# Moving strip work from VectorE to ScalarE, and one load ahead of another

### What is the reference?

```python
x = x + _L0_conv_ref(_gn(x), L0_conv_kernel, L0_conv_bias)   # the change acts here
x = x + _L1_conv_ref(_gn(x), L1_conv_W)                      # similarity of all tokens, squared
x = x + _L2_conv_ref(_gn(x), L2_conv_W)
x = x + _L3_conv_ref(_gn(x), L3_conv_W_in, ...)              # gated short convolution
...
def _L0_conv_ref(x, kernel, bias):
    context, center = jnp.split(x, 2, axis=-1)
    ...
    out = lax.conv_general_dilated(ctx_pad, ctx_k, window_strides=(1, 1), padding='VALID', ...)
    return out + jnp.einsum('bhwc,cf->bhwf', center, cen_k) + bias
```

### What does the change do?

For the last two chunks ScalarE normalises the edge pieces as well as the inner ones, and VectorE and TensorE's wait for it leave those chunks out. The load of `placed` is issued directly behind the constants, ahead of the first part of the strips and no longer behind it. The warming products behind the first statistics are six and no longer eight (`WARM_PRODUCTS[0]` holds those before the means and those behind them).

```diff
--- before.py
+++ after.py
@@ -106,7 +106,7 @@
 START_WARM = 13
 STRIPS_SHARED = 2
 PLACED_WIDTHS = (3 * C, LAYERS * HC, 1)
-WARM_PRODUCTS = ((0, 8), (10, 3), (6, 8), (10, 12))
+WARM_PRODUCTS = ((0, 6), (10, 3), (6, 8), (10, 12))
 OWN = 4
 PIECE = QT // OWN
 
@@ -296,11 +296,10 @@
             for n in range(CHUNKS):
                 sp.dma_start(X[:, chunk(n)], x[n]).then_inc(x_loaded[n], 16)
             sp.dma_start(consts[:], constants).then_inc(consts_loaded, 16)
+            sp.dma_start(placed[:], placed_weights).then_inc(placed_loaded, 16)
             for n in range(CHUNKS):
                 first, end = strip_part(n)
                 sp.dma_start(strips[:, :, first:end, :], x_strips[:, :, first:end, :]).then_inc(strip_loaded[n], 16)
-                if n == 0:
-                    sp.dma_start(placed[:], placed_weights).then_inc(placed_loaded, 16)
             sp.dma_start(w_in_nat[:], w_in.rearrange("(s d) c -> d s c", s=2)).then_inc(ssm_w_loaded, 16)
             sp.dma_start(dw[:], dw_w.rearrange("d o k -> d (o k)")).then_inc(ssm_w_loaded, 16)
             sp.dma_start(dw_bias[:], dw_b.rearrange("(d o) -> d o", o=1)).then_inc(ssm_w_loaded, 16)
@@ -390,9 +389,13 @@
             for n in range(CHUNKS):
                 act.wait_ge(strip_loaded[n], 16)
                 first, end = strip_part(n)
-                for h in range(1 if n < STRIPS_SHARED else 0, HALVES):
+                shared = n < STRIPS_SHARED
+                for h in range(1 if shared else 0, HALVES):
                     part = strip[h][:, first:end, STRIP_INNER]
                     ins = nc.scalar.activation(part, part, ACT.Identity, bias=nshift[:], scale=rstd[:])
+                for rows, edge in () if shared else STRIP_EDGES:
+                    part = strips[rows, :, first:end, edge]
+                    ins = nc.scalar.activation(part, part, ACT.Identity, bias=nshift[rows, :], scale=rstd[rows, :])
                 ins.then_inc(strip_act_ready, 1)
 
             act.wait_ge(wstd_in, 1)
@@ -507,9 +510,8 @@
             def normalise_strips(n):
                 dve.wait_ge(strip_loaded[n], 16)
                 first, end = strip_part(n)
-                if n < STRIPS_SHARED:
-                    part = strip[0][:, first:end, STRIP_INNER]
-                    normalised(part, part, slice(0, HC))
+                part = strip[0][:, first:end, STRIP_INNER]
+                normalised(part, part, slice(0, HC))
                 for rows, edge in STRIP_EDGES:
                     part = strips[rows, :, first:end, edge]
                     ins = normalised(part, part, rows)
@@ -575,7 +577,7 @@
 
             group_norm(1, mean_column=1, entries=CHUNKS)
             dve.wait_ge(norm_ready, 1)
-            for n in range(CHUNKS):
+            for n in range(STRIPS_SHARED):
                 normalise_strips(n)
             dve.wait_ge(placed_loaded, 16)
             for n, cols in enumerate(SHARED_COLS):
@@ -765,7 +767,8 @@
 
             pe.wait_ge(placed_loaded, 16)
             for n in range(CHUNKS):
-                pe.wait_ge(strip_dve_ready, n + 1)
+                if n < STRIPS_SHARED:
+                    pe.wait_ge(strip_dve_ready, n + 1)
                 pe.wait_ge(strip_act_ready, n + 1)
                 seam_above = n % 2 == 0
                 seam_ky, full_ky = (0, 2) if seam_above else (2, 0)
```

### Where does the old version spend its time?

The page is one execution under the profiler, slowest core; times in us unless marked ns, Lnnn a source line. Parts: engine busy times, 40 slices in busy tenths (PEclk is TensorE's granted clock), DMA queues, the critical chain, the costliest instruction groups (busy, mean ns, idle before and its releaser), DMA issues.

```text
span 527.2 us, 6352 instructions; the slowest of 8 cores (524.9 to 527.2 us)
## 1 busy us (share of the span) xinstructions
PE 516.4 (98%) x2520; PEld 232.9 (44%) x2520; DVE 433.2 (82%) x379; ACT 448.7 (85%) x418; POOL 42.6 (8%) x38
## 2 busy tenths in 40 slices
PE   7999999999999999999999999999999999999996
PEld 6484334444444444444466334444444444444444
DVE  3769858979997999979558938979999799979825
ACT  2349988999999999999947988999999999999944
POOL 3107500000000000000004800000000000000001
PEclk8989999999999999999999999999999999999999
DMA  8201100000000000000000200000000000000000
GB/s 216 76 1 30 41 1 1 0 1 0 1 0 2 1 1 0 0 1 0 2 1 17 54 0 1 1 1 1 1 0 1 0 1 0 1 1 1 1 0 21
DMA packets 5181, 6.33 MB, mean 12 GB/s; under 512 B 1248, under 2 KB 3616, under 8 KB 5152
## 3 DMA queue, kind: packets, MB, share of 16 engines
q1 hardware_dynamic: 5152, 5.93, 4.3%
HBM read 3.83 MB, written 0.26 MB: 8 GB/s over the span
## 4 chain that ended last, share of the span: by engine, by line
PE 95%; DVE 1%; DMA 1%; ACT 1%; issue 0%; SPq 0%
PE PS L910 26%; PE PS L894 22%; PE PS L895 21%; PE PS L924 17%; PE PS L780 2%; PE PS L821 2%; PE PS L744 2%; PE PS L829 1%; DMA consts<-in_constants_dram 1%; PE PS L952 1%; DVE X L669 1%; PE PS L845 1%; PE PS L945 0%; PE PS L756 0%; SPq L297 0%
## 5 line engine op out<-in xcount | busy, mean ns | idle before, releaser
L438 ACT ACTIVATE R<-PS 128x1024 f32<-128x1024 f32 x256 | 250.5, 1052 | 26.0 <-PE PS L895 26.0
L894 PE MATMUL PS<-XS 128*128 128x512 f16 x512 | 194.4, 380 | 0.3
L447 ACT ACTIVATE P<-R 128x2048 f32<-128x2048 f32 x100 | 194.2, 1945 | 0.0
L895 PE MATMUL PS<-XR,XS 128*128 128x512 f16 x512 | 194.0, 379 | 0.0
L650 DVE TENSOR_TENSOR Pl<-P,Ph 128x2048 f16<-128x2048 f32 x78 | 178.8, 2292 | 2.7
L646 DVE CAST Ph<-P 128x2048 f16<-128x2048 f32 x78 | 95.2, 1221 | 38.9 <-ACT P L447 37.7
L910 PE MATMUL PS<-Ph,TS 128*128 128x512 f16 x312 | 118.2, 379 | 0.0
L910 PE MATMUL PS<-Pl,TS 128*128 128x512 f16 x312 | 118.2, 379 | 0.0
L924 PE MATMUL PS<-P,TW 128*64 128x512 f32 x400 | 95.1, 603 | 0.0
L894 PEld LDWEIGHTS PS<-XS 128*128 128x128 f16 x512 | 50.0, 98 | 91.6 <-ACT R L438 18.4
L895 PEld LDWEIGHTS PS<-XR,XS 128*128 128x128 f16 x512 | 50.1, 98 | 53.9
(11 more groups left out here) (111 smaller groups left out, 197.3 us busy)
## 6 DMA issues: line engine op xcount, KB each, us to landing
strips<-in_strips_dram SPq DMA_DIRECT2D x3, 512.0 KB, 11.1
XR<-XS SPq DMA_DIRECT2D x20, 64.0 KB, 2.0
X<-in_x_dram SPq DMA_DIRECT2D x4, 256.0 KB, 4.0
strips<-in_strips_dram SPq DMA_DIRECT2D x1, 640.0 KB, 8.8
XS<-XR SPq DMA_DIRECT2D x8, 64.0 KB, 1.9
out_dram<-X SPq DMA_DIRECT2D x4, 64.0 KB, 2.0
placed<-in_placed_dram SPq DMA_DIRECT2D x1, 224.5 KB, 9.9
consts<-in_constants_dram SPq DMA_DIRECT2D x1, 213.0 KB, 6.1
```

What stands on the lines that cost most here:

```text
L438: nc.scalar.activation(Rr[step % R_SLOTS][:, e * 2 * BANK:(e + 1) * 2 * BANK], PS[:, bank:bank + 2, :].rearrange("p z n -> p (z n)"), ACT. ...
L447: nc.scalar.activation(Pp[step % P_SLOTS], Rr[step % R_SLOTS], ACT.Square).then_inc(sq_done, 1)
L894: mm(PS[:, bank, :], keys, XS[:, queries], start=True, stop=False)
L895: ins = mm(PS[:, bank, :], keys, XR[:, queries], start=False, stop=True)
```

### What were the times without the change?

| | us |
|---|---|
| time, median of 3 runs | 530.59 (529.74 to 531.1) |
| profiled execution, its own time | 528.98 |
| its span on the slowest core (core 3) | 527.2 |
| spans of all cores | 524.9 to 527.2 |
| TensorE matmul busy | 516.4 (98%) |
| ScalarE busy | 448.7 (85%) |
| VectorE busy | 433.2 (82%) |
| TensorE's share of the chain that ended last | 95% |
| first similarity matmul starts at | 41.45 |

### What did the forecast say?

The prediction took TensorE's matmuls to hold the end from the convolutions on, with VectorE close beside. Later convolutions +0.6, seam weights -0.3 and a little for the clock made +0.4 us: likeliest 531.0 us, range 529.7 to 532.8.

### Faster or slower?

Change in run time: +0.36%.

The changed kernel took 532.02 us (median of 16 runs, 530.38 upward) against 530.28 us of the kernel before beside it: 1.0036 of before, 95% interval 1.0024 to 1.0048. It is slower by 1.9 us (0.0036 x 530.28).

The account below looks back on a forecast made before the run.

Parts of the forecast that it names:

- likeliest case: Whole kernel: 531.0 us, with a chance of 0.70 for a time within 0.3% of before.
- the outcome that got a chance of 0.22: Whole kernel: slower by over 0.3%, chance 0.22.
- The sum: Opening, before the similarity stage: +0.6 - 0.3, and a little for the clock, +0.4 us in all.
- a little for the clock: TensorE's clock in the opening: a small unsized addition to +0.6 - 0.3, giving +0.4 us.
- the warning of "about +2 us, 532.6": TensorE idle from 13.4 to 14.9 us could delay the clock's rise some 3 us, costing half; about +2 us, 532.6.
- a price of +0.6 us: First strips near 13.2 us, so convolutions start near 14.9 us instead of 14.27: +0.6 in the sum.
- The net of +0.3 us: Opening: +0.6 for the later convolutions less 0.3 won back, before the little for the clock.
- the 0.3 us to be won from earlier seam weights: First chunk's convolutions: seam weights ready before the chunk asks for them, winning back about 0.3 us.
- the 2.4 us taken off VectorE: Last two chunks' edge pieces, six of ten, some 2.4 of 3.81 us, move to ScalarE; little reaches the end.
- The way to the other side: Opening: strips still land by 12.3 us, convolutions start half a microsecond sooner behind six products: 530.1 us.

### Why was the prediction right in its range and wrong in its likeliest case?

**The main cause.** The weights' load ahead of the first strips made the strips later, and two warming products fewer ended the warming sooner; between the two TensorE stood idle (0.6 to 3.0 us per core), and its clock stayed at half (1.2 of 2.4 GHz) for 10.2 us of the opening on five of eight cores, where before it was 6.8 at most. With the load moved and six products, and nothing else, the kernel took 1.0031 of the time before (1.0016 to 1.0045), against 1.0036 for the whole change; with the load moved alone it took 1.0002, with six products alone 1.0002, and with the whole change but eight products again 1.0012. That the clock is the carrier is read from the traces: the first chunk's 16 passes took 5.39 us on the slowest core for 2.97, and the last convolution ended at 27.7 us in the mean of the eight cores for 26.0 before, 27.8 with the two parts together, 26.3 and 26.2 with either alone, and 26.4 with the whole change and eight products.

**The range and the verdict.** 532.02 us lies inside 529.7 to 532.8. The likeliest case, 531.0 us and within 0.3%, did not come; the measured 1.0036 is in the outcome that got a chance of 0.22.

**The step that failed.** The sum counted "a little for the clock" and left the held-down clock to the warning of "about +2 us, 532.6". That warning is what happened, by its mechanism and nearly by its size. It was no rare case: five of eight cores showed it in one execution, and the metric takes the slowest of eight. There the sum went wrong: it took the warning for an outlier and chose the case without it. Half clock of 10.2 us for 6.8 is 3.4 us more, and at half speed each costs half, 1.7 us; the prediction had that as some 3 us, costing half. The two longest of them also had 3.4 us of half clock later, between 31 and 38 us. That stretch is in the kernel before too (two of eight cores), and the other three with 10.2 us took 528.5 us at most, against 531.0 and 529.4 for those two, so which core is the slowest is in part chance.

**Later strips.** The prediction had the first strips 0.8 to 1.8 us later, at a price of +0.6 us. Right as a fact: on core 3 they were first normalised at 13.30 us for 11.95, and its convolutions began at 14.88 us, where 14.9 stood (13.99 to 15.35 over the eight cores). From one execution to another the strips move nearly as much: in the mean of eight cores they came at 12.6 to 13.2 us in the five profiles with the load moved, and at 11.8 to 12.6 in the four without. The Trainium skill, page "DMA: Bandwidth & Descriptors", section "Queues, rings and completion order", says that each engine takes a queue's descriptors in ring order; the trace agrees, as 224.5 KB more ahead of them pushed back the strips' landing. As a price it is not borne out: with the load moved alone, in which the strips were late too, the kernel took 1.0002, at most 1.0010, and 0.6 us would be 1.0011. The net of +0.3 us, with the 0.3 us to be won from earlier seam weights, fits into that interval; the two can't be told apart in it.

**The edges.** The prediction said that little of the 2.4 us taken off VectorE would reach the end, since VectorE next waits for a root on ScalarE. True, though the six pieces were 1.9 us (17.64 to 19.54 us on core 3) and not 2.4. But it stopped at no gain. ScalarE takes 0.40 us for an edge piece that took VectorE 0.29, the root started at 22.98 us for 21.41 on core 3, and VectorE waited 3.20 us for it, where before it waited 0.48. The edges alone cost 1.0012 (1.0002 to 1.0022): a loss, where the prediction had nothing. That the wait makes this loss is not shown. In the profile with the edges alone it held TensorE back by 0.1 us on two cores and on no other; in the whole change by 0.33 us on cores 3 and 4, and not at all on the slowest core, since ten warming products run behind the last convolution anyway. It does not simply add up: beside the other two parts it moved the ratio from 1.0031 to 1.0036 at the middle, within both intervals. Where the clock is late the convolutions are late, and the root is waited for less (0.48 to 1.20 us on the five cores with 10.2 us).

**The way to the other side.** The way to a gain of half a microsecond asked for first strips landing by 12.3 us. They were first normalised at 12.42 to 13.78 us on the eight cores, so it had no ground.

What stays open: not every idle stretch costs. In the nine profiles, 16 cores with six products were idle for 0.66 us or more ahead of the convolutions, and 12 of them had 10.2 us of half clock; five cores with eight products were idle as long (0.76 to 1.45 us), and none had it; nor had any of the 51 cores with less idle time. So the shorter warming seems to count beside the idle stretch. Core 4 of the changed kernel was idle for 1.91 us and had only 3.4 us of half clock; its clock was back at 1.00 from 14 us on. Where the idle time falls against the clock's own rise may decide, but no run set that apart. Nor is it settled why the load put back, with six products and the edges on ScalarE, still took 1.0021: in its profile three cores had 10.2 us of half clock, and none had it with six products alone.

### What carries over to other kernels?

Products that only keep TensorE busy are best sized by the end of the wait that they cover (eight for six took the whole change from 1.0036 to 1.0012). Whoever moves a load or a producer must look again at where that wait ends on every core, and not shorten the cover in the same change on the strength of another transfer's earlier landing. A transfer issued first is paid for by the one that is needed first: here the convolutions need strips and weights both, and the strips have 1.5 us of work ahead of them that the weights have not. Work moved off a busy engine is worth only what the next thing that engine waits for allows; if the other engine has to do that thing too, the order there decides. And a wait is a cost only where it comes out ahead of TensorE: 3.20 us of VectorE's waiting moved the next layer's first matmul by 0.33.

### What did the runs show of the hardware?

A short idle stretch of TensorE, while its clock is at half, can go with a much longer half clock: 0.66 to 1.32 us idle ahead of the convolutions went with 10.2 us of half clock in place of 6.8 on four cores of the changed kernel (1, 2, 6 and 7) and on three (2, 3 and 7) with the load moved and six products alone. It need not: with eight products an idle stretch of 0.76 to 1.45 us went with 6.8 us or less on five cores out of five. The clock turned the spread of eight cores into time: in the executions of the changed kernel 16 of 120 core spans had a mean clock of 0.988 or less, with a mean of 530.2 us against 527.6, and in 9 of 15 such a core set the time. A second stretch of half clock, 3.4 us between 31 and 38 us, made about 1.5 us on the cores that had it (496.1 us for 494.6 from the next layer's first matmul to the end, on cores of the kernel before). Two changes that measure 1.0002 each can make 1.0031 together; the three intervals are wide (0.9993 to 1.0010, 0.9987 to 1.0017, 1.0016 to 1.0045), but a sum of the two effects at their middle, 1.0004, lies outside the last.
